# Attention: VectorE adds a task's last key tile to the one before it, and TensorE sums the result

**Trace summary.** The page is one execution under the profiler, slowest core; times in us unless marked ns, Lnnn a source line. Parts: engine busy times, 40 slices in busy tenths (PEclk is TensorE's granted clock), DMA queues, the critical chain, the costliest instruction groups (busy, mean ns, idle before and its releaser), DMA issues.

```text
span 1638.3 us, 33358 instructions
## 1 busy us (share of the span) xinstructions
PE 1538.0 (94%) x13184; PEld 1027.9 (63%) x13184; DVE 1194.9 (73%) x2796; ACT 903.1 (55%) x1778; POOL 810.8 (49%) x368
## 2 busy tenths in 40 slices
PE   4899999999999999987699999999999999999997
PEld 4778888887888877865455555455555555555432
DVE  3567777787787877768588877778887888778820
ACT  3545555555444445532266665666666666656664
POOL 4011111211121100102288797779787987887985
PEclk9999999999999999998599998999999999999999
DMA  6003335322222332235357676485585666866433
GB/s 130 19 19 96 83 83 121 96 81 68 69 64 83 83 85 65 79 93 151 97 126 180 143 156 133 96 200 126 117 185 125 142 154 140 190 131 153 107 82 71
DMA packets 96955, 180.99 MB, mean 110 GB/s; under 512 B 25132, under 2 KB 58976, under 8 KB 85600
## 3 DMA queue, kind: packets, MB, share of 16 engines
q1 hardware_dynamic: 84848, 105.81, 24.0%
q0 software_dynamic: 11568, 73.01, 21.8%
q10 hardware_dynamic: 384, 0.03, 0.0%
HBM read 68.73 MB, written 47.97 MB: 71 GB/s over the span
## 4 chain that ended last, share of the span: by engine, by line
PE 49%; ACT 1%; DVE 0%; issue 0%; POOLq 0%; ACTq 0%; DVEq 0%
PE ab L1595 16%; PE ab L1540 15%; PE ab L1508 13%; PE ab L1568 2%; PE ab L1552 2%; PE ab L1522 1%; ACT probs L1659 1%; PE ab L1515 0%; DVE res L1760 0%; POOLq L1390 0%; DVE wide L1739 0%; DVE inv_rows L1745 0%; ACT wide L1637 0%; ACTq L1658 0%; DVE inv L1741 0%
## 5 line engine op out<-in xcount | busy, mean ns | idle before, releaser
L1659 ACT ACTIVATE probs<-ab 128x512 f32<-128x512 f32 x960 | 498.7, 603 | 292.3 <-PE ab L1595 291.1
L1723 DVE TENSOR_REDUCE part_max<-ab 128x1 f32<-128x512 f32 x888 | 550.5, 680 | 122.4 <-PE ab L1508 121.3
L1702 POOL TENSOR_TENSOR prob_sum<-prob_sum,probs 128x2048 f32<-128x2048 f32 x118 | 549.0, 4652 | 50.6 <-ACT probs L1659 33.4
L1595 PE MATMUL ab<-qs,ks 98*128 98x512 f32 x960 | 406.4, 429 | 9.8 <-ACT probs L1659 4.9
L1508 PE MATMUL ab<-ks,qs 96*128 96x512 f32 x888 | 361.1, 407 | 0.0
L1595 PEld LDWEIGHTS ab<-qs,ks 98*128 98x128 f32 x960 | 182.4, 191 | 231.1 <-ACT probs L1659 119.7
L1540 PE MATMUL ab<-probs,vs 128*32 128x512 f32 x1920 | 257.4, 608 | 0.0
L330 POOL TENSOR_SCALAR resid<-h,res_scale,shift 128x256 f32<-128x256 f32 x64 | 34.8, 556 | 419.5 <-DVE shift L997 395.6
L1508 PEld LDWEIGHTS ab<-ks,qs 96*128 96x128 f32 x888 | 170.7, 192 | 36.8 <-DVE part_max L1723 9.0
L138 POOL DMA_INDIRECT emb<-in_emb,index x64 | 61.7, 964 | 249.8 <-PE tb L499 234.3
L1030 DVE TENSOR_TENSOR attn_t<-four,mask 128x512 f32<-128x512 f32 x128 | 82.2, 684 | 29.1 <-PE four L571 27.7
(11 more groups left out here) (179 smaller groups left out, 2622.7 us busy)
## 6 DMA issues: line engine op xcount, KB each, us to landing
probs<-probs POOLq DMA_DIRECT2D x59, 1024.0 KB, 7.0
ks<-scr_hi SPq DMA_DIRECT2D x76, 256.0 KB, 5.9
scr_hi<-hi SPq DMA_DIRECT2D x52, 256.0 KB, 3.1
scr_lo<-lo SPq DMA_DIRECT2D x52, 256.0 KB, 3.0
ks<-scr_lo SPq DMA_DIRECT2D x38, 256.0 KB, 6.1
vs<-scr_v SPq DMA_DIRECT2D x35, 256.0 KB, 6.9
scr_v<-v SPq DMA_DIRECT2D x16, 512.0 KB, 3.9
qs<-scr_hi SPq DMA_DIRECT2D x120, 64.0 KB, 6.4
```

Of the source, the lines that this page charges most:

```text
L1595: pe.matmul(out[:, :], ks[slot[load_of[g][j]]][0:NEG, kt * P:kt * P + P], qs[g % 3][0:NEG, j * 512:j * 512 + 512], start=True, stop=True)\
L1659: act.activation(probs[:, kt % RING, j * 512:j * 512 + 512], score_bank[i % 3][:, :], ACT.Exp, scale=SCALE).then_inc(sem("unit_emptied"), 1)
L1702: pool.tensor_tensor(acc, other, probs[:, kt % RING, :], ALU.add)\
L1723: dve.tensor_reduce(part_max[:, r % 2, qt, j:j + 1], max_bank[units(g, i) % 3][:, :], AX.X, ALU.max)\
```

**Timings so far.**

- the profiled execution / its span: 1640.1 / 1638.3 us
- TensorE busy, granted clock: 94%, 0.964 of full speed
- VectorE / ScalarE / GpSimd busy: 73% / 55% / 49%
- chain of waits, TensorE's share: 49%, most of it L1595, L1540, L1508
- sums on TensorE, L1552 and L1522: 264 and 120 matrix instructions, 592 ns each (8 to a tile, overlapping)
- row maxima, four reductions of a tile: 2.48 us
- GpSimd's additions of a tile, L1702: 133 of about 4.6 us
- VectorE, 128x512 addition of two SBUF operands (L1082): 692 ns
- VectorE, 128x256 product of an SBUF tile with itself (L1044): median 424 ns, longest 2352 ns

**Task.**

```python
q = q.reshape(b, t, h, dh).transpose(0, 2, 1, 3)
k = k.reshape(b, t, h, dh).transpose(0, 2, 1, 3)
v = v.reshape(b, t, h, dh).transpose(0, 2, 1, 3)
attn = jnp.einsum('bhqd,bhkd->bhqk', q, k) * scale
attn = jax.nn.softmax(attn, axis=-1)
attn_out = jnp.einsum('bhqk,bhkd->bhqd', attn, v)
```

**Modification.** In all tasks but the last TensorE no longer sums tiles 14 and 15. VectorE adds tile 15 to tile 14 in place, in four pieces of 128x512, one in each of the first four tiles of the next task, after the second of the tile's four maxima. TensorE sums the result once, at tile 4 (`LATE_AT`); the sum of `prob_sum` at tile 2 now opens the bank. The inversion moves from tile 3 to 5, its way back from 5 to 7, and GpSimd's normalisation behind its fourth addition instead of its third. ScalarE waits for the late additions before it writes over tiles 14 and 15.

```diff
-    TOTAL_AT, INVERT_AT, BACK_AT, OUT_AFTER, PROJECT_AT = 2, 3, 5, 3, 11
+    TOTAL_AT, LATE_AT, INVERT_AT, BACK_AT, OUT_AFTER, PROJECT_AT = 2, 4, 5, 7, 4, 11
...
     def by_pe(g):
-        return [14, 15] if g < TASKS - 1 else [11, 12, 13, 14, 15]
+        return [] if g < TASKS - 1 else [11, 12, 13, 14, 15]
...
                     pe.wait_ge(sem("pool_added"), NADD * g + len(by_pool(g)) - 1)
+                    last = g == TASKS - 1
+                    if not last and g:
+                        pe.wait_ge(sem("sum_read"), g)
+                        pe.wait_ge(sem("projected_added"), units_before[g])
                     for j in range(QB):
                         mm = pe.matmul(sum_bank[DH * j:DH * j + DH, :], ones[:, :],
-                                       prob_sum[:, g % 2, j * 512:j * 512 + 512], start=False, stop=True)
+                                       prob_sum[:, g % 2, j * 512:j * 512 + 512], start=not last, stop=last)
+                    if last:
+                        mm.then_inc(sem("sum_done"), 1)
+
+                def late(g):
+
+                    pe.wait_ge(sem("late_added"), QB * (g + 1))
+                    for j in range(QB):
+                        mm = pe.matmul(sum_bank[DH * j:DH * j + DH, :], ones[:, :],
+                                       probs[:, (KT - 2) % RING, j * 512:j * 512 + 512], start=False, stop=True)
                     mm.then_inc(sem("sum_done"), 1)
...
                             values(g - 1, KT - 1)
-                            sums(g - 1, KT - 1)
                         if kt == TOTAL_AT and g:
                             total(g - 1)
+                        if kt == LATE_AT and g:
+                            late(g - 1)
...
+                        if j == 0 and 0 <= of < TASKS - 1 and old >= KT - 2:
+                            act.wait_ge(sem("late_added"), QB * (of + 1))
...
+                def late_piece(g, j):
+
+                    dve.wait_ge(sem("unit_emptied"), NU * g + seq.index(("scores", KT - 1, j)) + 1)
+                    dve.wait_ge(sem("pv_done"), KT * g + KT - 1)
+                    cols = slice(j * 512, j * 512 + 512)
+                    a, b = probs[:, (KT - 2) % RING, cols], probs[:, (KT - 1) % RING, cols]
+                    dve.tensor_tensor(a, a, b, ALU.add).then_inc(sem("late_added"), 1)
...
-                        for of, i in max_units(g, kt):
+                        made = max_units(g, kt)
+                        for of, i in made[0:2]:
+                            reduce_unit(of, i)
+                        if g and kt < QB:
+                            late_piece(g - 1, kt)
+                        for of, i in made[2:]:
                             reduce_unit(of, i)
```

**Predicted.** TensorE was taken to set the attention's pace; border waits of 14 x 4 = 56 us less the 12 us gained gave +44, taken as +40 for GpSimd's phase: 1682 us, range 1650 to 1715, chance of slower 0.84.

**After the run.** Slower: a run takes 3.0% more time than it did.

The kernel takes 1689.28 us (median, 1687.95 to 1690.03) against 1641.38 us before, a ratio of 1.0295 with a 95% interval of 1.0271 to 1.0318: 48 us slower. That lies inside the range, 7 us above the point.

A forecast was written before the change was run, and what follows sets the result against it.

The forecast's parts named there:

- TensorE gains about 12 us by 14 tile sums less: Attention on TensorE: a tile's sum costs 0.86 us; two removed, one put back per task, 14 x 0.86 = 12 us less.
- VectorE's plain extra work nearly fits into its free time: VectorE has 0.6 us free per 3.07 us tile; an addition takes 0.69 us, plus 0.65 us row maxima at the second.
- An addition waits until GpSimd's ends: A two-SBUF-operand VectorE addition does not run beside a GpSimd addition; the o_sq product, 0.42 us otherwise, took 2.35 us.
- Three of four pieces are held, by 1.5, 2 and 2 us: At a task's border GpSimd adds without a gap, 4.6 us each, over the new task's first three tiles, holding three pieces.
- TensorE waits 4 us at each border: Four border tiles: VectorE 18.9 us against TensorE's 12.3 and 1.1, banks hide about 1; 14 x 4 = 56 us of waits.

**Why the prediction came out right, and where a step of it did not.**

The main cause of the 48 us is that a VectorE addition with both operands in SBUF does not run beside a GpSimd addition. With the four pieces replaced by transpositions of the same size and length, which read one SBUF operand, in the same places, the kernel took 1633.5 us instead of 1689.3. Nearly all of the loss is one piece: with the first alone as an addition and the other three as transpositions it took 1685.7 us.

- **TensorE gains about 12 us by 14 tile sums less: right.** Without the pieces at all the kernel took 1626.4 us, a ratio of 0.9931 to the kernel before, 11 us less. That gain was there and was lost elsewhere.
- **VectorE's plain extra work nearly fits into its free time: half right.** Four unheld pieces of 0.70 us per task border cost 7 us by the medians (1633.5 against 1626.4 us, with some 5 us of uncertainty) and 4.5 us by the attention's part of the two profiled executions: up to half a microsecond at each of 14 borders, and about half of the gain. The prediction had put it at nothing of its own.
- **An addition waits until GpSimd's ends: right.** It was read from one pair of operations in the first stage of the kernel before, where a product of 0.42 us took 2.35 and ended 0.28 us after GpSimd. With the change the piece that began at 1214.68 us ended 0.55 us after GpSimd's addition did. An addition of the same size with one operand in PSUM took 0.69 us in the middle of a GpSimd addition (at 1200.58 us). With GpSimd's additions cut into quarters the longest piece was 1.86 us instead of 5.06, and the time fell to 1650 to 1658 us. The Trainium skill, "SBUF — State Buffer", section "Who interferes with whom", states this as a lock on a read interface that the two engines share: a VectorE instruction with two SBUF inputs contends with a GpSimd instruction that reads SBUF, and one with at most one such input, outside the modes that use both ports, does not. Both halves agree with the traces: up to 5.06 us for the pieces as additions, at most 0.71 for them as transpositions.
- **Three of four pieces are held, by 1.5, 2 and 2 us: wrong.** That is the step that failed, in the size of the first and in the two others. The first was held for 2.9 to 4.0 us at 12 of the 14 borders, the second was free there (0.67 us), the third took 0.9 to 1.9 us (held 0.2 to 1.3), the fourth 0.68. The first piece begins only 0.4 to 1.5 us after GpSimd has started an addition of 4.6 us, so that nearly the whole of it lies ahead; the prediction had 1.5 us. For the others it let GpSimd go on adding without a gap, as before the change. But the first hold stops TensorE, TensorE holds back ScalarE's next tile, and GpSimd then waits for that tile, 4.05 us in the border shown, so that the second piece finds it idle. With the other three as additions and the first not, the picture of the prediction came nearer (two holds at a border, of 1.0 and 1.4 us at three borders, of at most 0.15 and 1.6 to 1.75 us at eight), and the kernel took only 1650.0 us.
- **TensorE waits 4 us at each border: right as a sum, with other terms in it.** From the first task's inversion to the thirteenth's it is 701.6 us with the change and 642.9 without the pieces, so 58.5 and 53.6 us a task, 4.9 more. The wait is less than 4 us: 35.8 us over 14 borders, 2.6 at each and 3.3 at most. Behind each stop comes a stretch at 1.2 GHz (granted clock 0.50 from 1220 to 1225 us), in which the same work takes 4.29 us instead of 2.27; the prediction had no term for the clock. That TensorE falls to half clock after standing and is released by work is what the Trainium skill, "TensorE: Matmul & The Clock Gate", Part 1, tells. The case agrees for the stops: the clock fell at each of the 13 borders with a stop of 1.4 to 3.3 us, and it was 0.96 over the attention; with the holds spread over three pieces it fell at two (after stops of 1.1 and 2.5 us), and the mean was 1.00. It also fell without a stop, behind small products (at 1457 us in that kernel and at 1012.5 us in the kernel before).

So the size came out right in part by luck: one long hold and a fallen clock stood in place of three short holds, and short holds were worth much less. Of the 52 us that the first piece costs as an addition, TensorE's wait for the maxima is 31.5 (34.6 us against 3.1 with transpositions). The clock is worth some 25 to 30, an estimate: 0.04 of the 700 us from 880 to 1580. The two come to a little more than the 52; how they overlap stays open, as no run took the clock away alone.

**What to carry to other kernels.**

Before work is moved to an engine with free time, look at what its operands come through: a VectorE addition of two SBUF tiles beside long GpSimd additions is priced by the rest of the GpSimd instruction, not by its own length. Such a hold is not seen as a wait: the profile shows it as a long duration (minimum 673, maximum 5058 ns on one line), so look at the spread of a line beside its mean. And one long hold cost more here than several short ones: 39 us of hold in one piece per border made TensorE wait 34.6 us and cost 52, 29 us over three pieces made it wait 10.1 and cost 17. Where nothing on the critical path stands behind the held engine, as at the last border, even 9 us of hold cost nothing. Cutting the other engine's instructions was free here (1638.0 against 1641.2 us) and limited the damage.

**What was not expected of the hardware.**

VectorE gets its turn between two GpSimd instructions that stand one behind the other with no wait between them: with the quarters of 128x512, none of the 56 pieces took over 1.86 us. A stop of 1.4 to 3.3 us in the middle of a busy kernel was followed by TensorE at 1.2 GHz at 13 of 13 borders, and the clock fell also where TensorE had been busy for 7 us without a gap, just behind small output products (granted clock 0.57 from 1457 to 1461 us). In the kernel before, four additions of 128x512 on GpSimd in place of one of 128x2048 made it busy for 641 us instead of 591 between 880 and 1580 us, and the kernel no slower.
